# First batch of a cross-attention and graph kernel: four Gram strips in four open banks, with the splitting work on other engines

### Which function is being tuned?

```python
# x (8,100,512), ctx (8,1444,512), fside (8,100,100), mask (8,1444)
Q = x @ Wq.T + bq;  K = ctx @ Wk.T + bk;  Vv = ctx @ Wv.T + bv     # 32 heads of 16
scores = where(mask != 0, Q K^T / sqrt(16), -inf)
h = x + (softmax(scores) @ Vv) @ Wo.T + bo
points = layernorm(h) * ln_g + ln_b                                  # (8,100,512)
sq = sum(ctx * ctx, axis=1)                                          # xyz = ctx
d2 = sq[:, :, None] + sq[:, None, :] - 2 * einsum('bdn,bdm->bnm', ctx, ctx)
idx = top_k(-d2, 8)
for i in range(4):
    p = where(points >= 0, points, 0.01 * points)
    c = einsum('oi,bin->bon', fside[i], p)
    gn = einsum('oi,bikn->bokn', fside[i], gather(p, idx))
    points = (c + gn.sum(2)) / 9 + points
```

### What does the change do?

The four strips of the first batch are summed together, tile by tile, in four banks that stay open (`first_banks`), and only then copied out by ACT. Weight matrices 0 and 1 are turned between the tiles of the last chunks, 2 after the tail, 3 after the queries; the turned weights use four banks, not six. ACT makes the leading parts and DVE the rests of the first batch; POOL no longer takes part in that. ACT issues the mask loads, and SP goes on with the context without them. The running counts of live tiles move behind the first eight weight rests on DVE, and POOL clears `q_max`.

```diff
@@ -165,7 +165,8 @@
         adj_banks = [psB, psS[0]]
         a_banks = [*psS, psA, psG[1]]
         s_banks = [*psS, psA]
-        w_banks = [psA, psB, psS[0], psK[1], *psG]
+        w_banks = [psA, psB, psS[0], psK[1]]
+        first_banks = [psK[0], psS[1], *psG]
 
 
         ident_made = sem("ident_made")
@@ -344,15 +345,7 @@
 
         @block.sync
         def _(sp):
-            for o in range(2):
-                load_ctx(sp, 0, o)
-
-            sp.wait_ge(mask_cleared, 1)
-            for s in range(TILES):
-                r0 = S - P * (s + 1)
-                m = P if r0 >= 0 else TAIL
-                sp.dma_start(mask_int[B * s:B * s + B, 0:m], mask[:, max(r0, 0):max(r0, 0) + m]).then_inc(mask_landed, 16)
-            for o in range(2, LOADS):
+            for o in range(LOADS):
                 load_ctx(sp, 0, o)
             sp.dma_start(xq[:], x_rows[0:L, :]).then_inc(xq_landed, 16)
             for i, w in enumerate((wq, wk, wv, wo)):
@@ -410,6 +403,7 @@
             pool.memset(ident_wide[:], 0.0)
             pool.memset(compact[:], 0.0)
             pool.memset(v_cur[:], 0.0)
+            pool.memset(q_max[:], HIDE)
             pool.memset(head_rows[:], 1.0).then_inc(const_made, 1)
             pool.iota(slot_no[:], pattern=[[1, TILES], [0, B]], base=1, channel_multiplier=0,
                       allow_small_or_imprecise_dtypes=True).then_inc(const_made, 1)
@@ -436,9 +430,6 @@
                                pattern=[[0, 1]], channel_multiplier=-1).then_inc(rests_step, 1)
             pool.wait_ge(rests_step, 3)
             pool.tensor_scalar(leads[:], rests[:], -1.0, 1.0, ALU.mult, ALU.add).then_inc(rests_step, 1)
-            convert(0, 0)
-            convert(0, 1)
-
             pool.wait_ge(ident_made, 2)
             pool.wait_ge(const_made, 2)
             pool.tensor_scalar(ident_half[:], ident[:], 0.5, None, ALU.mult)
@@ -568,20 +559,36 @@
                     sc.wait_ge(wt_done, i + 1)
                     sc.activation(wT[w][0][:, t, :], w_banks[i % len(w_banks)][:], ACT.Copy, scale=W_UP).then_inc(wt_hi_ready, 1)
 
+            sc.wait_ge(mask_cleared, 1)
+            for s in range(TILES):
+                r0 = S - P * (s + 1)
+                m = P if r0 >= 0 else TAIL
+                sc.dma_start(mask_int[B * s:B * s + B, 0:m], mask[:, max(r0, 0):max(r0, 0) + m]).then_inc(mask_landed, 16)
+
+            sc.wait_ge(rows_cleared, 1)
+            for o in range(LOADS):
+                i = first_chunk(o)
+                sc.wait_ge(ctx_landed[o], ctx_landings(o))
+                for rows, t0, t1 in chunk_parts(o):
+                    sc.activation(ctx_hi[0:rows, i + t0:i + t1, :], landing(0, o)[0:rows, t0:t1, :],
+                                  ACT.Copy).then_inc(early_hi_ready if o < 2 else late_hi_ready, 1)
+
             split_queries(0)
             sc.wait_ge(mask_turned, 1)
             sc.activation(mask_col[:], psA[:, 0:TILES * B], ACT.Copy).then_inc(mask_col_ready, 1)
+            weights(0)
+            weights(1)
+            sc.wait_ge(small_landed, 16 * 7)
+            sc.activation(bias_parts[0:3 * KC, :], bias_rows[:], ACT.Copy, scale=W_UP).then_inc(bias_hi_ready, 1)
+            sc.wait_ge(bias_turned, 1)
+            sc.activation(bvT[0][:], psA[:, 2 * KC:3 * KC], ACT.Copy, scale=O_UP).then_inc(bv_hi_ready, 1)
+            x_turned(0)
             for k in range(KC):
-                strip_out(0, k)
-                weights(k)
-                if k == 1:
-
-                    sc.wait_ge(small_landed, 16 * 7)
-                    sc.activation(bias_parts[0:3 * KC, :], bias_rows[:], ACT.Copy, scale=W_UP).then_inc(bias_hi_ready, 1)
-                    sc.wait_ge(bias_turned, 1)
-                    sc.activation(bvT[0][:], psA[:, 2 * KC:3 * KC], ACT.Copy, scale=O_UP).then_inc(bv_hi_ready, 1)
-                    x_turned(0)
+                sc.wait_ge(strip_done, k + 1)
+                sc.activation(strips[k][:], first_banks[k][:, 0:D - k * P], ACT.Copy).then_inc(strip_ready, 1)
+            weights(2)
             queries(0)
+            weights(3)
             sc.wait_ge(side_turned, 1)
             sc.activation(sideT[:].rearrange("p k o -> p (k o)"), psK[0][0:L, 0:BLOCKS * L], ACT.Copy).then_inc(sideT_ready, 1)
 
@@ -693,15 +700,16 @@
                     v.wait_ge(ctx_landed[o], (c + 1) * ctx_landings(o))
                     v.tensor_copy(ctx_hi[:, i:i + QC, :], landing(c, o)).then_inc(early_hi_ready, 1)
 
-            def convert_late():
-
-
-                v.wait_ge(rows_cleared, 1)
-                for o in range(2, LOADS):
-                    i = first_chunk(o)
-                    v.wait_ge(ctx_landed[o], ctx_landings(o))
-                    for rows, t0, t1 in chunk_parts(o):
-                        v.tensor_copy(ctx_hi[0:rows, i + t0:i + t1, :], landing(0, o)[0:rows, t0:t1, :]).then_inc(late_hi_ready, 1)
+            def first_rests(o):
+
+                i = first_chunk(o)
+                for j, (rows, t0, t1) in enumerate(chunk_parts(o)):
+                    if o < 2:
+                        v.wait_ge(early_hi_ready, o + 1)
+                    else:
+                        v.wait_ge(late_hi_ready, o - 1 + j)
+                    v.tensor_tensor(ctx_lo[0:rows, i + t0:i + t1, :], landing(0, o)[0:rows, t0:t1, :],
+                                    ctx_hi[0:rows, i + t0:i + t1, :], ALU.subtract).then_inc(lo_ready, t1 - t0)
 
             def stack_tail(c):
 
@@ -716,7 +724,8 @@
                     v.scalar_tensor_tensor(home[0:STACK, :], ctx_hi[0:STACK, 0, :], leads[0:STACK, j:j + 1], home[0:STACK, :],
                                            ALU.mult, ALU.add).then_inc(tail_ready, 1)
 
-            convert(0)
+            v.wait_ge(rows_cleared, 1)
+            first_rests(0)
 
             v.wait_ge(mask_landed, 16 * TILES)
             v.tensor_scalar(mask_val[:], mask_int[:], 0.0, None, ALU.not_equal).then_inc(mask_step, 1)
@@ -726,29 +735,28 @@
             v.tensor_scalar(mask_16[:], mask_val[:], 1.0, HIDE, ALU.subtract, ALU.mult).then_inc(mask_step, 1)
             v.wait_ge(mask_step, 3)
             v.tensor_scalar(mask_val[:], mask_val[:], 1.0, -MASKED, ALU.subtract, ALU.mult).then_inc(mask_step, 1)
-            convert_late()
+            for o in range(1, LOADS):
+                first_rests(o)
 
             v.wait_ge(const_made, 2)
             v.wait_ge(lively_done, 1)
             v.tensor_tensor(lively[:], psB[0:1, 0:TILES * B], slot_no[:], ALU.mult).then_inc(mask_step, 1)
             v.wait_ge(mask_step, 5)
             v.tensor_reduce(counts[0:1, 0:B], lively[:].rearrange("p (s b) -> p b s", b=B), AX_X, ALU.max).then_inc(mask_step, 1)
-            v.wait_ge(mask_step, 6)
-            v.tensor_scalar(counts[0:1, 0:B], counts[0:1, 0:B], 1.0, None, ALU.max)
-            v.memset(counts[0:1, B:B + 1], 0.0).then_inc(mask_step, 1)
-            for b in range(1, B):
-                v.wait_ge(mask_step, 6 + b)
-                v.tensor_tensor(counts[0:1, B + b:B + b + 1], counts[0:1, B + b - 1:B + b], counts[0:1, b - 1:b], ALU.add).then_inc(mask_step, 1)
-            v.wait_ge(mask_step, 6 + B)
-            v.tensor_copy(table[0:1, 0:2 * B], counts[:]).then_inc(table_ready, 1)
             v.wait_ge(rests_step, 4)
             stack_tail(0)
 
             for i in range(4 * KC):
                 w, t = wT[i // KC], i % KC
-                if i == KC:
-                    for e in range(2):
-                        v.memset(q_max[half_rows(1 - e), e::2], HIDE)
+                if i == 2 * KC:
+                    v.wait_ge(mask_step, 6)
+                    v.tensor_scalar(counts[0:1, 0:B], counts[0:1, 0:B], 1.0, None, ALU.max)
+                    v.memset(counts[0:1, B:B + 1], 0.0).then_inc(mask_step, 1)
+                    for b in range(1, B):
+                        v.wait_ge(mask_step, 6 + b)
+                        v.tensor_tensor(counts[0:1, B + b:B + b + 1], counts[0:1, B + b - 1:B + b], counts[0:1, b - 1:b], ALU.add).then_inc(mask_step, 1)
+                    v.wait_ge(mask_step, 6 + B)
+                    v.tensor_copy(table[0:1, 0:2 * B], counts[:]).then_inc(table_ready, 1)
                 if i == 2 * KC:
                     v.wait_ge(bias_hi_ready, 1)
                     v.scalar_tensor_tensor(bias_parts[PART:PART + 3 * KC, :], bias_rows[:], W_UP, bias_parts[0:3 * KC, :],
@@ -1069,12 +1077,28 @@
 
             wn = len(w_banks)
 
-            def weights(w):
+            def first_strips(i):
+
+                c = TILES - 1 - i
+                if i % QC == 0:
+                    pe.wait_ge(lo_ready, i + QC)
+                if c == 0:
+                    pe.wait_ge(tail_ready, 2)
+                for k in range(KC):
+                    bank = first_banks[k][:, 0:D - k * P]
+                    if c == 0:
+                        nc.tensor.matmul(bank, tail_side[0][0:STACK, k * P:k * P + P], tail_side[1][0:STACK, k * P:D],
```

(54 more changed lines are left out.)

### Where does the old version spend its time?

One profiled execution on the slowest core, in us unless ns is written; L12 is line 12 of the kernel. 1 busy time (PEld: TensorE's weight loads), 2 busy tenths in 40 slices (PEclk: granted clock), 3 DMA queues, 4 the chain that ended last, 5 costly groups with the idle time before them and its releaser, 6 DMA issues.

```text
span 591.4 us, 14888 instructions
## 1 busy us (share of the span) xinstructions
PE 532.3 (90%) x5480; PEld 395.5 (67%) x5481; DVE 418.6 (71%) x843; ACT 239.5 (41%) x447; POOL 191.6 (32%) x158
## 2 busy tenths in 40 slices
PE   3698799999799999999978997999799998999876
PEld 1387667667587677766766676657675766767655
DVE  5857876867867755586688668875877598864744
ACT  0246457414464217741454125521562155422521
POOL 8700222906070022281607142532435051501000
PEclk9999989999799999999989998999989999999979
DMA  7930003312212000312121203030303030000000
GB/s 256 320 123 2 1 1 106 92 43 66 56 51 84 0 3 11 104 55 79 39 79 34 100 14 104 28 106 0 117 28 106 0 117 16 0 1 15 1 0 16
DMA packets 18660, 35.10 MB, mean 59 GB/s; under 512 B 1660, under 2 KB 1760, under 8 KB 18636
## 3 DMA queue, kind: packets, MB, share of 16 engines
q1 hardware_dynamic: 18636, 34.78, 18.1%
HBM read 33.14 MB, written 1.64 MB: 59 GB/s over the span
## 4 chain that ended last, share of the span: by engine, by line
PE 66%; DVE 17%; issue 12%; ACT 2%; DMA 1%; DVEq 1%; POOL 1%; ACTq 0%; POOLq 0%; SPq 0%
PE psK L1065 10%; PE psS L1065 10%; PE psB L1046 8%; PE psK L1160 6%; PE psA L1034 4%; PE psK L1169 4%; DVE tile_max L836 3%; DVE near L914 3%; PE psS L1301 3%; PE psS L1255 2%; DVE marked L920 2%; PE psG L1012 2%; PE psS L1190 2%; PE psK L1267 2%; DVE lre L767 1%
## 5 line engine op out<-in xcount | busy, mean ns | idle before, releaser
L426 POOL TENSOR_TENSOR ctx_lo<-ctx,ctx_hi 128x1536 f16<-128x1536 f32 (+2 forms) x37 | 96.2, 2623 | 1.0 <-DVE ctx_hi L694 1.0
L1065 PE MATMUL psK<-ctx_hi 128*128 128x256 f16 (+1 forms) x176 | 58.1, 330 | 14.1 <-POOL ctx_lo L426 14.0
L487 POOL TENSOR_TENSOR diag<-strip,ident_half 128x128 f32<-128x128 f32 x32 | 17.7, 558 | 153.4 <-ACT strip L546 153.4
L1065 PE MATMUL psK<-ctx_lo,ctx_hi 128*128 128x256 f16 (+1 forms) x176 | 58.1, 330 | 0.0
L1065 PE MATMUL psK<-ctx_hi,ctx_lo 128*128 128x256 f16 (+1 forms) x176 | 58.0, 330 | 0.0
L554 ACT ACTIVATE u_hi<-psA 128x400 f16<-128x400 f32 x28 | 14.1, 504 | 99.0 <-PE psA L1034 98.9
L774 DVE TENSOR_TENSOR u_lo<-psA,u_hi 128x400 f16<-128x400 f32 x28 | 16.1, 575 | 47.3 <-ACT u_hi L554 47.3
L497 POOL TENSOR_TENSOR rstd<-moments,power 100x1 f32<-100x1 f32 x8 | 4.4, 555 | 126.1 <-DVE moments L942 126.1
L647 ACT ACTIVATE probs<-psS,mask_cur 128x400 f32<-128x400 f32 x72 | 40.0, 595 | 12.8 <-PE psS L1259 12.8
L836 DVE TENSOR_REDUCE tile_max<-psS 100x4 f32<-100x512 f32 x48 | 30.9, 686 | 18.7 <-PE psS L1190 18.3
L1065 PE MATMUL psS<-ctx_hi 128*128 128x128 f16 (+1 forms) x176 | 43.8, 273 | 0.0
(11 more groups left out here) (279 smaller groups left out, 1406.5 us busy)
## 6 DMA issues: line engine op xcount, KB each, us to landing
ctx<-in_ctx SPq DMA_DIRECT2D x23, 768.0 KB, 4.7
ctx<-in_ctx SPq DMA_DIRECT2D x7, 512.0 KB
xq<-in_x SPq DMA_DIRECT2D x8, 200.0 KB
xr<-in_x SPq DMA_DIRECT2D x8, 200.0 KB
out<-pts SPq DMA_DIRECT2D x8, 200.0 KB
ctx<-in_ctx SPq DMA_DIRECT2D x21, 72.0 KB
k_stash<-in_L_xattn_Wq SPq DMA_DIRECT2D x1, 1024.0 KB, 9.8
k_stash<-in_L_xattn_Wk SPq DMA_DIRECT2D x1, 1024.0 KB, 12.0
```

The source lines that it names most:

```text
L426: pool.tensor_tensor(ctx_lo[0:rows, i + t0:i + t1, :], landing(c, o)[0:rows, t0:t1, :], ctx_hi[0:rows, i + t0:i + t1, :], ALU.subtract).th ...
L1065: last = nc.tensor.matmul(strip_banks[k % 2][:, 0:D - k * P], left[:, c, k * P:k * P + P], right[:, c, k * P:D], start=i + j == 0, stop=False)
```

### How fast was the old version?

| what | before |
|---|---|
| timed runs, median (lowest to highest) | 594.18 us (592.97 to 595.63) |
| profiled execution, span | 591.4 us |
| PE, DVE, ACT, POOL busy | 90%, 71%, 41%, 32% of the span |
| mean granted TensorE clock | 0.974 of full speed |
| first matmul of strip 0 starts | 10.29 us |
| PE busy in 10 to 35 us | 18.88 us of 25 |
| last setup product ends, first transpose of the loop starts | 50.56 us, 52.25 us |

### What did the forecast say?

PE was taken to set the pace in the first 52 us, starved by waits; 6.3 us removed less 3.2 us of new waits gave about 3 us, most reaching the end: 590.7 us, range 587.0 to 594.3 us.

### Did it help?

The kernel now needs 0.65% less time.

| what | before | after |
|---|---|---|
| timed runs, median (lowest to highest) | 594.56 us (590.64 to 596.91), 20 runs | 590.48 us (587.23 to 595.35), 20 runs |
| ratio after to before | | 0.9935, 95% interval 0.9917 to 0.9953 |
| profiled execution, span | 591.4 us | 587.6 us |
| first matmul starts | 10.29 us | 11.03 us |
| first transpose of the loop starts | 52.25 us | 50.76 us |

The changed kernel is 4.1 us faster (594.56 - 590.48). The forecast was 590.7 us. In the two traces, though, the loop starts only 1.49 us earlier, not the 3 us forecast. One run further down, of the open strips alone, took 597.38 us in a slower state; its median of 591.44 us counts it (590.74 us without it), the ratios and the half-clock figures leave it out.

The account below looks back on a forecast made before the run.

Parts of the forecast that it names:

- The main cause: Summing of the first batch's strip 0: four open strips give PE over twice the work per chunk, removing 5.8 us idle.
- the start: First matmul of the setup: only some 0.5 us earlier, as ACT spends about 4.24 us on mask issues first.
- the bias wait: Third weight matrix in the setup: a new wait of about 1 us for DVE's counts and bias rests.
- the wait for the fourth weight matrix: Product at the setup's end: a new wait of 1.5 to 2.3 us, as ACT copies the queries first.
- The net: Start of the loop over the first batch: 6.3 - 3.2 = about 3 us earlier, up to 4.5 us.
- The other side: ACT's single line delays first matmul about 3 us, fourth weight another 5 us: 596.5 us; chance 0.07 for over 0.5% slower.

### Why the time was right and two steps were not

**The main cause** is that PE no longer waits between the tiles of the first batch. Before, it waited 3.7 us for rests and 2.1 us for the stacked tail while it summed the first strip; after, it runs from 11.03 us to the tail without a wait, as the forecast said. The forecast gave the open strips as the reason: more work per chunk. The runs show that they suffice, but also that the faster split suffices for the rests; the wait for the tail went only in the runs with the open strips (with the faster split alone it was 2.6 us). With the strips open and the split left on DVE and POOL the kernel took 591.44 us; with the split on ACT and DVE and the strips in sequence it took 592.38 us, against 595.28 us before. Both parts remove the same 3.7 us, so their gains do not add: in the last column of the table below they are worth 2.3 and 3.2 us apart, and 2.6 us together with the other moves.

**Missed: the start.** The forecast had the first matmul 0.5 us earlier; it came 0.74 us later (10.29 to 11.03 us). The term left out was the activation table load of ACT, 1.28 us. Before, it ran at 0.84 us, off the path; now it stands between the mask issues and the first leading part. With the mask loads put back on SP alone the first matmul came at 10.18 us, and the table load still stood ahead of the copy. Without the load it would have come at about 9.75 us (an estimate, 11.03 - 1.28); no run moved the load alone. Two sizes were short as well: the mask issues took 4.90 us on ACT, not 4.24 us, and a rest 1.89 us on DVE, not 1.7 us. The Trainium skill, page "ScalarE: Activation LUTs", says under its table-load gate that the load is placed right before the call that needs it. The trace agrees on the place. The Trainium skill gives about 2.7 us for it there, a drain included, and on the same page, under what a load costs, about 1283 ns for the load itself. The 1.28 us measured agrees with the load itself; a drain does not show, as the copy starts at 7.37 us, 0.01 us behind the load.

**Held: the bias wait.** The third weight matrix was forecast to wait about 1 us for the counts and the bias rests on DVE; 0.8 us was measured.

**Missed in size: the wait for the fourth weight matrix.** It was given 1.5 to 2.3 us and took 3.2 us. The order behind it was read rightly: four query copies of ACT, 2.07 us together, then the copies of the weights. The sum counted one rest of 0.68 us behind them, but the matrix has four tiles, and their rests follow one another on DVE, from 44.27 to 46.76 us: 2.5 us. (The three terms of the sum, 1.99, 0.61 and 0.68 us, make 3.3 us, from which the forecast went to 2.3 us without a reason given; in the trace the chain from the first query copy to the last rest takes 5.2 us, and PE's own work fills 2.1 us of it.) It also left out what the wait does to the clock. The wait left PE idle for most of 44 to 47 us, the granted clock fell to 0.50, and the bias product took 4.11 us, not 2.59 us; the same wait of 3.2 us, with the mask loads back on SP and with the open strips on the old split, was followed by 4.17 and 4.20 us. With the weight copies put ahead of the query copies alone the wait was 1.5 us, the clock stayed at 1.00, the product took 2.79 us, and the median fell from 590.48 to 588.65 us. So the idle time before the product, and not the product itself, brings the half clock. The page "TensorE: Matmul & The Clock Gate" of the Trainium skill, section on HAM oscillation, says that a long enough wait makes the matmuls behind it run at half clock; the granted clock of 0.50 agrees. The length of a wait did not decide alone, though: before the change a wait of 2.6 us was followed by 1.00, and with only the split moved one of 2.6 us by 0.57.

**The net** was forecast as 3 us at the loop's start, and was 1.49 us there. One term in its favour was missing from the forecast as well: the 1.69 us that PE idled between the bias product and the loop are gone. The total still came out near the forecast (590.7 forecast, 590.48 measured), although the loop's start gained only half of what was forecast, so the agreement is partly luck. Where the other 2.6 us came from can be told in part. The time of a run goes with its mean granted clock. A line through 84 runs of six kernels, with one slope for all, gives 0.36 us for each us at the lower level. At equal time on that level the differences to the kernel before are:

| kernel | median, us | loop starts, us | mean time at half clock per run, us | against before at equal half-clock time, us |
|---|---|---|---|---|
| before | 595.28 | 52.25 | 37.4 ± 0.9 | |
| full change | 590.48 | 50.76 | 32.5 ± 1.3 | -2.6 |
| change with mask loads on SP | 589.81 | 50.08 | 35.1 ± 2.5 | -3.4 |
| split alone | 592.38 | 50.05 | 38.1 ± 1.1 | -3.2 |
| open strips alone | 591.44 | 51.80 | 34.7 ± 2.3 | -2.3 |
| change with last weights ahead of queries | 588.65 | 48.06 | 32.3 ± 2.2 | -4.5 |

(Time at half clock is 2 x (1 - mean granted clock) x span, ± one standard error; the differences in the last column have standard errors of 0.25 to 0.37 us. Loop starts are from one trace each. The full change was timed in another job than the other rows.) At equal time at half clock the change is worth 2.6 us. That is near what the setup gives without its own spell at half clock: 1.49 us at the loop's start plus 1.5 us lost in the slow product, 3.0 us. The remaining 1.5 to 1.8 us of the 4.1 us goes with less time at half clock (32.5 against 37.4 us, at 0.36 us each). Why those runs had less of it, though the setup adds a spell of its own, was not settled; the loop's code is the same in both. In the traces the gain past the setup shows up in steps: the transposed row maxima of the eight batches come 1.0, 1.1, 2.6, 2.6, 3.8, 5.1, 5.1 and 5.1 us earlier. One of these steps, 1.5 us in the second batch, falls where only the kernel before runs at half clock.

**The other side did not come.** The forecast's way to a slower time was a first matmul some 3 us late and a fourth weight matrix 5 us late. That way expected both delays rightly in kind, but the first matmul was 0.74 us late, and the product behind the fourth matrix waited 3.2 us.

### What carries over to other kernels?

When a wait is removed by more work per arriving tile, ask whether the wait's cause goes away as well by a faster producer; either may do, and their gains do not add. Work that is moved to the end of a setup has to be followed there through every engine's queue: copies put behind four others cost 1.7 us of waiting (3.2 against 1.5 us) and another 1.3 us at half clock (4.11 against 2.79 us). And when an engine gets its first real work earlier, look where its one-time table load now falls.

### What did the runs show of the hardware?

- A wait of 3.2 us of PE took the granted clock to 0.50, and twelve matmuls of 512 columns took 4.11 us, not 2.59 us. In the run with only the split moved to ACT and DVE, a wait of 2.6 us was followed by a mean granted clock of 0.57 from 23 to 27 us. In the run with the last weights ahead of the queries, a wait of 1.5 us was not followed by a fall. Length alone does not sort them: before the change PE waited 2.6 us (16.71 to 19.34 us) and the clock stayed at 1.00 up to 23 us, and with the open strips on the old split it fell to 0.50 from 37 to 40 us behind two waits of 0.9 and 0.8 us.
- The idle 1.69 us between the bias product and the first matmul of the loop was 0.56 us when the product had waited 1.5 us, and was absent when it had waited 3.2 us and run at half clock. That PE's queue gets ahead with the loop's set-up meanwhile fits this, and was not tested.
- A DVE write of 96x128 half-precision numbers took 2.83 us beside a subtraction of POOL (3.09 us), and 0.22 us in the changed kernel, where POOL ran no subtraction then. With the open strips on the old split, where POOL subtracts again, it took 2.83 us. The seven additions of the live-tile counts took 4.55 us before, mostly beside POOL's subtractions, and 1.24 us after, without them. Before, the counts ended at 23.93 us, 1.45 us after POOL's last rest, and only then was the tail stacked.
